# A liquid cell kept as a running sum in PSUM, with the state update moved to GpSimd

## The chip, the cores and the metric

The kernel runs on one core of a Trainium2 chip. The metric is the device time of one execution in microseconds (us), as the median of several runs.

## The reference, cut to what matters

The program is a two-layer transformer block on a sequence of 2048 tokens of 128 features. The change touches one stage of layer 0, the "liquid" cell after the attention: eight steps of a small recurrent cell, for all tokens at once.

```python
DT = 0.1
x = x + attn
ctx = attn.reshape(b * s, d)
xs = _ln(x, g1, b1).reshape(b * s, d)
vs = jnp.zeros_like(xs)
def step(carry, _):
    xs, vs = carry
    u = jnp.tanh(ctx @ w_ctx + xs @ w_x + b_inl)
    vn = vs + DT * (u - xs - vs)
    xn_ = xs + DT * vn
    return ((xn_, vn), None)
(xs, vs), _ = jax.lax.scan(step, (xs, vs), None, length=8)
x = x + xs.reshape(b, s, d)
```

## The kernel before, in words

The program is written engine by engine: each engine has its own instruction stream, and streams wait for one another only through semaphores (`wait_ge` before an instruction, `then_inc` on one). A stage is a function with a block of such streams; all engines meet at the end of a block.

Features lie on the 128 partitions and the 2048 tokens along the row, in NB = 4 blocks of QB = 512 columns, each as wide as one of the eight PSUM banks. In `liquid` the attention's output is `ctx_in` (`attended`), the normalised state is `xs` (`normed`), and `x2` and `dst` are both `h`. The stage `ln1_` comes before it and the stage `ln2_` after it; both are layer norms by `layer_norms`, whose TensorE stream also holds filler products (L570).

- TensorE computes `w_ctx` times `ctx_in` once for each block (L680); then in each of eight steps, block by block, it adds two float32 products in PSUM: the identity times the stored drive (L687) and `w_x` times the state (L688). A float32 product of 512 columns appears in the trace as two matmul records.
- ScalarE stores the drive with its bias (L695), then takes the tanh in place in PSUM (L699).
- VectorE has three operations a block and step: tanh minus state into `change` (L709), velocity times 0.9 plus change (L711, the velocity lies in PSUM and holds ten times the reference's), and state plus 0.01 times velocity (L714). At the end one operation adds the state to `h` (L717). Before the loop it clears the velocity (L703).
- GpSimd and the DMA queues do nothing in this stage. The loop over the steps is a loop of the machine (`Fori`).

A "unit" below is one block in one step: 4 x 8 = 32 units, in the order step by step, block by block. A block's next step needs that block's new state.

Of the kernel before, what the change touches and what calls it, by code (L numbers as in the profile page):

```python
# [12 lines left out]
F32 = mybir.dt.float32  # L13
BF16 = mybir.dt.bfloat16
F32R = mybir.dt.float32r
U32 = mybir.dt.uint32
ALU = mybir.AluOpType
ACT = mybir.ActivationFunctionType
# [24 lines left out]
P = 128; S = 2048; H = 16; HD = 8  # L43
QB = 512
NT = S//P
NB = S // QB
# [418 lines left out]
D = P  # L465
# [193 lines left out]
            head_rows.load_first(sp, 0)  # L659


def liquid(nc, tag, c, ctx_in, w_ctx, w_x, bias, xs, x2, dst):


    STEPS = 8
    with ExitStack() as ctx:
        sb = lambda n, s: ctx.enter_context(nc.sbuf_tensor(tag + n, s, F32))
        sem = c.semaphores.of(tag)
        drive = sb("drive", [P, S])
        change = sb("change", [P, 2, QB])  # L670
        u_ps = ctx.enter_context(nc.psum_tensor(tag + "u_ps", [P, NB, QB], F32))
        v_ps = ctx.enter_context(nc.psum_tensor(tag + "v_ps", [P, NB, QB], F32))
        s_drive_ps = sem("drive_product"); s_zero = sem("v_zeroed")
        s_pre = sem("before_tanh"); s_u = sem("u_ready"); s_change = sem("change_ready"); s_v = sem("v_ready"); s_xs = sem("xs_ready")
        block = ctx.enter_context(nc.Block())

        @block.tensor
        def _(pe):
            for b in range(NB):
                mm = pe.matmul(u_ps[:, b, :], w_ctx[:, :], ctx_in[:, b * QB:(b + 1) * QB], start=True, stop=True)  # L680
                mm.then_inc(s_drive_ps, 1)
            with pe.Fori(0, STEPS) as n:
                for b in range(NB):
                    cols = slice(b * QB, (b + 1) * QB)

                    pe.wait_ge(s_xs, n * NB + b + 1)
                    pe.matmul(u_ps[:, b, :], c.ident[:, :], drive[:, cols], start=True, stop=False)  # L687
                    pe.matmul(u_ps[:, b, :], w_x[:, :], xs[:, cols], start=False, stop=True).then_inc(s_pre, 1)  # L688

        @block.scalar  # L690
        def _(act):
            for b in range(NB):
                act.wait_ge(s_drive_ps, b + 1)

                act.activation(drive[:, b * QB:(b + 1) * QB], u_ps[:, b, :], ACT.Identity, bias=bias).then_inc(s_xs, 1)  # L695
            with act.Fori(0, STEPS) as n:
                for b in range(NB):
                    act.wait_ge(s_pre, n * NB + b + 1)
                    act.activation(u_ps[:, b, :], u_ps[:, b, :], ACT.Tanh).then_inc(s_u, 1)  # L699

        @block.vector
        def _(dve):
            dve.memset(v_ps[:, :, :], 0.0).then_inc(s_zero, 1)  # L703
            dve.wait_ge(s_zero, 1)
            with dve.Fori(0, STEPS) as n:
                for b in range(NB):
                    cols = slice(b * QB, (b + 1) * QB)
                    dve.wait_ge(s_u, n * NB + b + 1)
                    dve.tensor_tensor(change[:, b % 2, :], u_ps[:, b, :], xs[:, cols], ALU.subtract).then_inc(s_change, 1)  # L709
                    dve.wait_ge(s_change, n * NB + b + 1)  # L710
                    dve.scalar_tensor_tensor(out=v_ps[:, b, :], in0=v_ps[:, b, :], scalar=0.9, in1=change[:, b % 2, :],  # L711
                                             op0=ALU.mult, op1=ALU.add).then_inc(s_v, 1)
                    dve.wait_ge(s_v, n * NB + b + 1)
                    dve.scalar_tensor_tensor(out=xs[:, cols], in0=v_ps[:, b, :], scalar=0.01, in1=xs[:, cols],  # L714
                                             op0=ALU.mult, op1=ALU.add).then_inc(s_xs, 1)
            dve.wait_ge(s_xs, (STEPS + 1) * NB)
            dve.tensor_tensor(dst[:, :], x2[:, :], xs[:, :], ALU.add).then_inc(s_zero, 1)  # L717


def gelu_ffn(nc, tag, c, src, w1, b1, w2, b2, base, gain, x, norms):  # L720
# [1058 lines left out]
def adaln_kernel(nc, ins, out):  # L1779

    at, n_vec = vector_columns()
    with ExitStack() as ctx:
# [64 lines left out]
        with ExitStack() as own:  # L1847
            h = own.enter_context(nc.sbuf_tensor("h0", [P, S], F32))
            layer_norms(nc, "ln0_", c, [(x, h, mod(0, 1), mod(0, 0)), (h, normed, vec("g_attn"), vec("b_attn"))])
            await_loads(s_later, later)  # L1850
            causal_attention(0, normed, vec("qkv_b", 0), vec("qkv_b", 1), vec("qkv_b", 2), vec("out_b"), attended, c.one, h, h)
            layer_norms(nc, "ln1_", c, [(h, normed, vec("g1"), vec("b1"))])
            liquid(nc, "liq_", c, attended, w_ctx, w_x, vec("b_inl"), normed, h, h)
            layer_norms(nc, "ln2_", c, [(h, normed, vec("g2"), vec("b2"))])
            gelu_ffn(nc, "ffn_", c, normed, ff_w1, lambda f: vec("ff_b1", f), ff_w2, vec("ff_b2"), h, mod(0, 2), x,
                     [(x, attended, mod(0, 4), mod(0, 3)), (attended, normed, vec("ln1_w"), vec("ln1_b"))])
# [136 lines left out]
```

## Time and profile before

| | |
|---|---|
| Median of 3 runs | 2009.16 us (2008.94 to 2009.20) |
| The profiled execution | 2006.54 us, of which 2004.7 us are the span of the profile |
| Mean granted TensorE clock | 0.906 of full speed |
| Busy over the span | PE 1739.2, DVE 1290.1, ACT 1019.5, POOL 183.4 us |
| The liquid stage | from 542.5 us to 617.1 us of the span |

PE is TensorE, PEld its weight load, DVE VectorE, ACT ScalarE, POOL GpSimd. All positions are microseconds from the start of the span. In a timeline row the columns are start, duration, engine, line, operation, output<-input, shape and count; in brackets the idle time before it and what ended that. Where several instructions are merged (x4), the duration runs from the start of the first to the end of the last. A granted clock of 1.00 is 2.4 GHz and 0.50 is 1.2 GHz.

### The profile page before, as it was taken

To read this page: it belongs to the slowest core of one execution; us is meant where nothing else is said; L and a number is where in the kernel's file an instruction comes from. 1 tells how busy PE (TensorE), PEld (TensorE's weight loads), DVE (VectorE), ACT (ScalarE), POOL (GpSimd) and SP (SyncE) were. 2 spreads that over 40 slices of the span, in tenths; PEclk is the share of its full clock that TensorE was granted. 3 is DMA by queue.
4 is the path that set the end of the run, shared out by engine and by line. 5 is a ranking of instruction groups with operands and counts; after the bars stand their busy time and mean duration, and the time that the engine had idled before them with its cause. 6 is when DMAs were issued, how large, how long until landed. Compare 5 with 4: busy or idle time off the path is not lost. (4 is left out here: it accounts for less than half of the span.)

```text
span 2004.7 us, 30831 instructions
## 1 busy us (share of the span) xinstructions
PE 1739.2 (87%) x10621; PEld 802.4 (40%) x10621; DVE 1290.1 (64%) x3465; ACT 1019.5 (51%) x1702; POOL 183.4 (9%) x282
## 2 busy tenths in 40 slices
PE   5489999999897687799999997975899999995897
PEld 3222323232433433577777523331222222233565
DVE  2488989896494357566665333445898989946233
ACT  4247767677445553233334333342576767753442
POOL 0200000000000010000000151010000000010563
PEclk9679989899998799899999877995899999997898
DMA  3311111101100114000000000012111110025112
GB/s 118 90 48 36 41 41 46 36 28 35 46 0 0 37 58 124 23 1 1 1 1 1 1 0 0 0 40 68 45 55 45 43 50 23 23 69 167 37 42 90
DMA packets 60768, 80.77 MB, mean 40 GB/s; under 512 B 13472, under 2 KB 41688, under 8 KB 60312
## 3 DMA queue, kind: packets, MB, share of 16 engines
q1 hardware_dynamic: 57256, 72.12, 11.7%
q0 software_dynamic: 2496, 5.14, 0.9%
q8 instruction: 85, 1.39, 0.3%
q10 hardware_dynamic: 864, 1.57, 0.3%
q14 instruction: 67, 0.55, 0.1%
HBM read 45.56 MB, written 35.56 MB: 40 GB/s over the span
## 5 line engine op out<-in xcount | busy, mean ns | idle before, releaser
L375 ACT ACTIVATE att_probs<-att_s 128x1024 f32<-128x1024 f32 (+3 forms) x640 | 538.5, 900 | 305.1 <-PE att_s L413 194.8
L335 DVE TENSOR_REDUCE att_pmax<-att_p 128x1 f32<-128x512 f32 x768 | 484.6, 683 | 64.3 <-PE att_p L400 59.8
L400 PE MATMUL att_p<-kb,qb 64*128 64x512 bf16 (+3 forms) x1280 | 358.7, 380 | 47.0 <-DVE att_pmax L335 25.4
L432 PE MATMUL att_acc<-att_probs,vb 128*9 128x512 f32 (+3 forms) x2560 | 320.5, 555 | 0.0
L413 PE MATMUL att_s<-qb,kb 64*128 64x512 bf16 (+3 forms) x1280 | 274.3, 373 | 33.7 <-DMA qb<-att_turned 28.9
L400 PEld LDWEIGHTS att_p<-kb,qb 64*128 64x128 bf16 x1280 | 97.2, 95 | 410.6 <-DVE att_pmax L335 228.5
L334 DVE CUSTOM_DVE_ANT_0 att_masked<-att_p,consts 128x128 bf16<-128x128 f32 (+3 forms) x512 | 232.4, 485 | 38.2 <-PE att_p L400 36.9
L1220 ACT ACTIVATE moa_probs<-moa_s_ps,moa_negmax 128x512 f32<-128x512 f32 x128 | 87.9, 697 | 201.2 <-DVE moa_negmax L1190 201.2
L1161 PE MATMUL moa_acc<-moa_turned,values 128*128 128x128 f32 x1024 | 142.2, 282 | 4.7 <-DVE moa_turned L1180 3.0
L1139 PE MATMUL moa_s_ps<-keys,queries 128*128 128x512 f32 (+3 forms) x352 | 126.3, 483 | 16.1 <-PEq L1032 14.3
L1161 PEld LDWEIGHTS moa_acc<-moa_turned,values 128*128 128x128 f32 x1024 | 124.0, 191 | 31.2 <-DVE moa_turned L1180 25.4
L413 PEld LDWEIGHTS att_s<-qb,kb 64*128 64x128 bf16 x1280 | 72.9, 96 | 85.1 <-ACT att_probs L375 35.7
L417 PE MATMUL att_s<-consts_bf 64*128 64x128 bf16 x1024 | 89.8, 220 | 0.0
L309 POOL TENSOR_TENSOR att_split<-att_negmax,att_nothing 128x8 bf16<-128x8 f32 x64 | 12.8, 200 | 792.8 <-DVE att_negmax L339 792.8
L1188 DVE TENSOR_REDUCE moa_pmax<-moa_s_ps 128x1 f32<-128x512 f32 x128 | 82.2, 683 | 4.0 <-PE moa_s_ps L1143 3.0
L1196 DVE TENSOR_REDUCE moa_total<-moa_sums 128x1 f32<-128x4 f32 x32 | 5.0, 156 | 121.4 <-ACT moa_probs L1220 121.4
L1300 POOL TENSOR_TENSOR mo_routed<-queries,mo_mask 128x512 f32<-128x512 f32 x32 | 40.4, 1268 | 391.8 <-ACT mo_mask L1286 391.8
L417 PEld LDWEIGHTS att_s<-consts_bf 64*128 64x128 bf16 x1024 | 66.3, 96 | 23.5 <-issue 1.8
L1139 PEld LDWEIGHTS moa_s_ps<-keys,queries 128*128 128x128 f32 x352 | 57.1, 194 | 41.0 <-issue 30.2
L1153 PE MATMUL moa_turn_ps<-consts,moa_probs 128*128 128x128 f32 x512 | 71.7, 273 | 1.3 <-DVE moa_probs L1205 1.3
L432 PEld LDWEIGHTS att_acc<-att_probs,vb 128*9 128x9 f32 x2560 | 40.0, 89 | 79.0 <-issue 58.4
L1668 DVE TENSOR_TENSOR exp_hidden<-exp_silu,exp_b_ps 128x512 f32<-128x512 f32 x39 | 26.8, 688 | 67.1 <-PE exp_b_ps L1513 67.1
(312 smaller groups left out, 2333.1 us busy)
## 6 DMA issues: line engine op xcount, KB each, us to landing
o_parts<-att_o_sb SPq DMA_DIRECT2D x62, 256.0 KB, 2.5
band<-near_band SPq DMA_DIRECT2D x8, 512.0 KB, 4.3
exp_w_sb<-in_L_ffn_w SPq DMA_DIRECT2D x4, 1024.0 KB, 10.1
att_strips<-o_parts SPq DMA_DIRECT2D x12, 256.0 KB, 3.4
near<-band SPq DMA_DIRECT2D x16, 192.0 KB, 3.8
kb<-k_rows SPq DMA_DIRECT2D x28, 96.0 KB
qb<-q_rows SPq DMA_DIRECT2D x28, 96.0 KB
choice_rows<-in_empty_rows SPq DMA_DIRECT2D x1, 2515.5 KB, 10.2
```

The lines of the kernel that those rows point to most:

```text
L334: dve.tensor_tensor_reduce(masked[:, m%3, 0:w], p1[:, bank, 0:w], c.causal[:, QB-w:QB], 1.0, NEG, ALU.add, ALU.max, accum_out=place).then_ ...
L335: else: dve.tensor_reduce(place, p1[:, bank, 0:w], AX.X, ALU.max).then_inc(s_free, 1)
L375: act.activation(probs[:, x%N_PROBS, :, 0:w], s2[:, x%2, :, 0:w], ACT.Exp).then_inc(s_exp, 1)
L400: mm = pe.matmul(p1[:, bank, 0:w], qb[head(h), u, i*P:(i+1)*P], kb[head(h), u, k0:k0+w], start=True, stop=True)
L413: mm = pe.matmul(s2[:, e%2, h, 0:w], kb[head(h), u, t*P:(t+1)*P], qb[head(h), u, b*QB+f:(b+1)*QB], start=True, stop=True)
L417: mm = pe.matmul(s2[:, e%2, h, 0:P], c.ident_halves[head(h), part, :], c.mask_k[head(h), part, :], start=False, stop=True, skip_group_chec ...
L432: mm = pe.matmul(acc[strip:strip+HD+1, f:QB], vb[:, 2*n+h, t, :], probs[:, e%N_PROBS, h, 0:w], start=(t == 0 or (t == 1 and b > 0)), stop= ...
L1139: mm = pe.matmul(s_ps[:, k, a - k0:z - k0], q, keys[:, which, a:z], start=(a == k0), stop=True, skip_group_check=True)
L1153: mm = pe.transpose(turn_ps[:, k % 2, j * P:(j + 1) * P], probs[:, i % 2, k * QB + j * P:k * QB + (j + 1) * P], c.ident[:, :])
L1161: mm = pe.matmul(acc[:, i % 2, 0:P], values[:, 4 * k + j, :], turned[:, k, j * P:(j + 1) * P], start=(k == 0 and j == 0), stop=(k == C - 1 ...
L1188: dve.tensor_reduce(pmax[:, i % 2, k:k + 1], s_ps[:, k, :], AX.X, ALU.max).then_inc(s_max, 1)
L1220: act.activation(probs[:, i % 2, k * QB:(k + 1) * QB], s_ps[:, k, :], ACT.Exp, bias=negmax[:, i % 2:i % 2 + 1], accum_out=sums[:, i % 2, k ...
```

## The change

The tanh argument of each block now stays in its PSUM bank through all steps. Step 0 builds it from two products (`w_ctx` with `ctx_in`, `w_x` with `xs`); each later step adds `w_x`/100 times the velocity to it, because the state grows by just that (GAIN = 100: `state` holds a hundred times the reference's state, `speed` ten times its velocity, and state grows by `speed`). Ahead of it stands a bfloat16 product with an all-zero weight (`nothing`), which adds zero. Ten products of filler columns (`LIQUID_WARMERS`) open the stage.

ScalarE scales the weights (`w_small`) and the state once, takes the tanh with the bias as an operand into a ring of two PSUM banks (`target_ps`), and copies each new velocity into another ring of two PSUM banks (`speed_ps`). GpSimd adds the velocity to the state in SBUF. VectorE has two operations a unit: `speed` = `target_ps` - `pull`/100, and, two units behind, `pull` = `state` - 90 times `speed_ps`; in the last step the second is the addition to `h`, from two SBUF operands. The machine loop is written out. Removed are the stored drive (L680, L695 and the identity product L687), the three VectorE operations (L709, L711, L714), the clearing (L703) and the addition of whole rows (L717).

```diff
+LIQUID_WARMERS = 10
...
+    GAIN = 100.0
...
+        u_ps = ctx.enter_context(nc.psum_tensor(tag + "u_ps", [P, NB, QB], F32))
+        target_ps = ctx.enter_context(nc.psum_tensor(tag + "target_ps", [P, 2, QB], F32))
+        speed_ps = ctx.enter_context(nc.psum_tensor(tag + "speed_ps", [P, 2, QB], F32))
...
+        units = [(n, b) for n in range(STEPS) for b in range(NB)]
+        N = len(units)
...
         @block.tensor
         def _(pe):
+            for _ in range(LIQUID_WARMERS): pe.matmul(target_ps[:, 1, :], c.filler[:, 0:P], c.filler[:, :], start=True, stop=True).then_inc(s_warm, 1)
+            for u, (n, b) in enumerate(units):
+                cols = slice(b * QB, (b + 1) * QB)
+                if n == 0:
+                    pe.matmul(u_ps[:, b, :], w_ctx[:, :], ctx_in[:, cols], start=True, stop=False)
+                    pe.matmul(u_ps[:, b, :], w_x[:, :], xs[:, cols], start=False, stop=True).then_inc(s_u, 1)
+                else:
+                    if u == NB:
+                        pe.wait_ge(s_w, 1)
+                        pe.wait_ge(s_none, 1)
+                    pe.wait_ge(s_speed, u - NB + 1)
+                    pe.matmul(u_ps[:, b, :], nothing[:, :], c.filler[:, :], start=False, stop=True, skip_group_check=True)
+                    pe.matmul(u_ps[:, b, :], w_small[:, :], speed[:, b, :], start=False, stop=True, skip_group_check=True).then_inc(s_u, 1)
 
         @block.scalar
         def _(act):
+            act.activation(w_small[:, :], w_x[:, :], ACT.Copy, scale=1.0 / GAIN).then_inc(s_w, 1)
             for b in range(NB):
+                act.activation(state[:, b, :], xs[:, b * QB:(b + 1) * QB], ACT.Copy, scale=GAIN).then_inc(s_state, 1)
+            def copy_speed(u):
+                act.wait_ge(s_speed, u + 1)
+                if u >= 2: act.wait_ge(s_pull, u - 1)
+                act.activation(speed_ps[:, u % 2, :], speed[:, units[u][1], :], ACT.Copy).then_inc(s_copy, 1)
+            act.wait_ge(s_warm, LIQUID_WARMERS)
+            for u, (n, b) in enumerate(units):
+                act.wait_ge(s_u, u + 1)
+                if u >= 2: act.wait_ge(s_speed, u - 1)
+                act.activation(target_ps[:, u % 2, :], u_ps[:, b, :], ACT.Tanh, bias=bias).then_inc(s_target, 1)
+                if u >= 1 and u - 1 < N - NB: copy_speed(u - 1)
+
+        @block.gpsimd
+        def _(pool):
+            pool.memset(nothing[:, :], 0.0).then_inc(s_none, 1)
+            for u, (n, b) in enumerate(units):
+                if n == 0: pool.wait_ge(s_state, b + 1)
+                else: pool.wait_ge(s_pull, u - NB + 1)
+                pool.wait_ge(s_speed, u + 1)
+                pool.tensor_tensor(state[:, b, :], state[:, b, :], speed[:, b, :], ALU.add).then_inc(s_moved, 1)
 
         @block.vector
         def _(dve):
+            def pull_back(u):
+                n, b = units[u]
+                dve.wait_ge(s_moved, u + 1)
+                if n == STEPS - 1:
                     cols = slice(b * QB, (b + 1) * QB)
+                    dve.scalar_tensor_tensor(out=dst[:, cols], in0=state[:, b, :], scalar=1.0 / GAIN, in1=x2[:, cols],
+                                             op0=ALU.mult, op1=ALU.add).then_inc(s_dst, 1)
+                else:
+                    dve.wait_ge(s_copy, u + 1)
+                    dve.scalar_tensor_tensor(out=pull[:, b, :], in0=speed_ps[:, u % 2, :], scalar=-0.9 * GAIN, in1=state[:, b, :],
+                                             op0=ALU.mult, op1=ALU.add).then_inc(s_pull, 1)
+            for u, (n, b) in enumerate(units):
+                dve.wait_ge(s_target, u + 1)
+                if n == 0:
+                    dve.tensor_tensor(speed[:, b, :], target_ps[:, u % 2, :], xs[:, b * QB:(b + 1) * QB], ALU.subtract).then_inc(s_speed, 1)
+                else:
+                    dve.wait_ge(s_pull, u - NB + 1)
+                    dve.scalar_tensor_tensor(out=speed[:, b, :], in0=pull[:, b, :], scalar=-1.0 / GAIN, in1=target_ps[:, u % 2, :],
+                                             op0=ALU.mult, op1=ALU.add).then_inc(s_speed, 1)
+                if u >= 2: pull_back(u - 2)
+            for u in range(N - 2, N): pull_back(u)
```

## Rows read from the trace of the kernel before

**Rows 1.** The profile page, its first line

```profile
span 2004.7 us, 30831 instructions
```

**Rows 2.** Busy time by stretch: engines' busy us (instructions), clock, DMA share, GB/s

```profile
542.40:548.80 6.40, 6.29 (x15) 2.96 (x16) 1.76 (x1) 4.61 (x6) 0.00 (x0) 1.00 0.01 3
548.80:614.76 65.96, 58.19 (x122) 20.95 (x120) 63.72 (x96) 27.02 (x38) 0.00 (x0) 0.98 0.00 0
```

**Rows 3.** Groups of instructions, 540.7 to 617.3: busy us, mean ns | idle before

```profile
L711 DVE SCALAR_TENSOR_TENSOR liq_v_ps<-liq_v_ps,liq_change 128x512 f32<-128x512 f32 x32 | 22.4, 700 | 1.1
L714 DVE SCALAR_TENSOR_TENSOR normed<-liq_v_ps,normed 128x512 f32<-128x512 f32 x32 | 22.1, 692 | 1.1
L709 DVE TENSOR_TENSOR liq_change<-liq_u_ps,normed 128x512 f32<-128x512 f32 x32 | 21.8, 681 | 4.1 <-ACT liq_u_ps L699 4.1
L699 ACT ACTIVATE liq_u_ps<-liq_u_ps 128x512 f32<-128x512 f32 x32 | 18.6, 582 | 33.3 <-PE liq_u_ps L688 33.2
...
L695 ACT ACTIVATE liq_drive<-liq_u_ps,vectors 128x512 f32<-128x512 f32 x4 | 2.7, 687 | 2.0 <-PE liq_u_ps L680 2.0
```

**Rows 4.** Timeline of the liquid stage: its start, one unit, its end

```profile
542.50 3.67 PE L680 MATMUL liq_u_ps<-attended,w_ctx 128*128 128x512 f32 x8 [1.12 <-PEq L560]
...
546.92 1.28 ACT L699 ACT_TABLE_LOAD   x1
...
548.83 0.69 DVE L709 TENSOR_TENSOR liq_change<-liq_u_ps,normed 128x512 f32<-128x512 f32 x1 [4.09 <-ACT liq_u_ps L699]
...
563.38 1.12 PE L687 MATMUL liq_u_ps<-liq_drive,consts 128*128 128x512 f32 x2
...
564.34 1.02 PE L688 MATMUL liq_u_ps<-normed,w_x 128*128 128x512 f32 x2
...
565.40 0.58 ACT L699 ACTIVATE liq_u_ps<-liq_u_ps 128x512 f32<-128x512 f32 x1 [1.43 <-PE liq_u_ps L688]
...
614.79 2.29 DVE L717 TENSOR_TENSOR h<-h,normed 128x2048 f32<-128x2048 f32 x1
```

**Rows 5.** Timelines elsewhere: runs of like instructions on DVE, ACT and PE

```profile
300.74 3.67 DVE L335 TENSOR_REDUCE att_pmax<-att_p 128x1 f32<-128x512 f32 x6
...
539.17 1.50 ACT L546 ACTIVATE ln_tokens<-ln_token_ps,ln_shift,ln_rstd 128x128 f32<-128x128 f32 x4 [0.44 <-DVE ln_shift L530]
...
538.42 1.46 PE L570 MATMUL ln_unused_ps<-consts 128*128 128x512 bf16 x6
```

**Rows 6.** Groups of ACT over the whole span

```profile
L631 ACT ACTIVATE part_h<-qkv_full 128x512 bf16<-128x512 f32 x16 | 10.1, 630 | 7.2 <-DVE qkv_full L619 6.8
...
L554 ACT ACTIVATE normed<-ln_back_ps,vectors 128x512 f32<-128x512 f32 x12 | 9.4, 786 | 0.2
```

**Rows 7.** Timeline of the stage with GpSimd products (L1300), in layer 0

```profile
1138.55 4.95 POOL L1300 TENSOR_TENSOR mo_routed<-queries,mo_mask 128x512 f32<-128x512 f32 x4 [359.26 <-ACT mo_mask L1286]
...
1144.68 0.60 ACT L1286 ACTIVATE mo_mask<-mo_first_ps 128x512 f32<-128x512 f32 x1 [4.17 <-PE mo_first_ps L1256]
...
1145.35 1.27 POOL L1300 TENSOR_TENSOR mo_routed<-queries,mo_mask 128x512 f32<-128x512 f32 x1 [1.85 <-ACT mo_mask L1286]
```

**Rows 8.** VectorE's line beside those products: duration min/median/max ns

```profile
L1311 DVE COPY_PREDICATED mo_routed<-mo_second_ps,queries x32: 695/736/747, 1139.8 to 1212.5; 128x512 f32<-128x512 uint32 x32
```

**Rows 9.** Timeline at the attention's end: POOL and DVE together, DVE alone

```profile
512.66 1.27 POOL L315 TENSOR_TENSOR att_strips<-att_strips 128x512 f32<-128x512 f32 x1 [6.79 <-DMA att_strips<-o_parts]
512.73 1.75 DVE L361 SCALAR_TENSOR_TENSOR h<-attended,consts,h 128x512 f32<-128x512 f32 x1
...
526.62 0.75 DVE L361 SCALAR_TENSOR_TENSOR h<-attended,consts,h 128x512 f32<-128x512 f32 x1
```

**Rows 10.** PE alone by stretch: busy us, granted clock, DMA share, GB/s

```profile
557.00:560.00 3.00, 3.00 (x8) 1.00 0.00 0
...
612.00:615.00 3.00, 0.00 (x0) 0.58 0.00 0
617.40:620.00 2.60, 2.59 (x9) 0.50 0.00 0
```

More of the change, by code:

```diff
@@ L668, in liquid @@
         sem = c.semaphores.of(tag)
-        drive = sb("drive", [P, S])
-        change = sb("change", [P, 2, QB])
-        u_ps = ctx.enter_context(nc.psum_tensor(tag + "u_ps", [P, NB, QB], F32))
-        v_ps = ctx.enter_context(nc.psum_tensor(tag + "v_ps", [P, NB, QB], F32))
-        s_drive_ps = sem("drive_product"); s_zero = sem("v_zeroed")
-        s_pre = sem("before_tanh"); s_u = sem("u_ready"); s_change = sem("change_ready"); s_v = sem("v_ready"); s_xs = sem("xs_ready")
+        state = sb("state", [P, NB, QB])
+        speed = sb("speed", [P, NB, QB])
+        pull = sb("pull", [P, NB, QB])
+        nothing = ctx.enter_context(nc.sbuf_tensor(tag + "nothing", [P, P], BF16))
+        w_small = sb("w_small", [P, D])
+        u_ps = ctx.enter_context(nc.psum_tensor(tag + "u_ps", [P, NB, QB], F32))
+        target_ps = ctx.enter_context(nc.psum_tensor(tag + "target_ps", [P, 2, QB], F32))
+        speed_ps = ctx.enter_context(nc.psum_tensor(tag + "speed_ps", [P, 2, QB], F32))
+        s_w = sem("weights_scaled"); s_state = sem("state_ready"); s_u = sem("u_ready"); s_target = sem("target_ready")
+        s_pull = sem("pull_ready"); s_speed = sem("speed_ready"); s_moved = sem("state_moved"); s_copy = sem("speed_copied"); s_none = sem("zeros_ready"); s_warm = sem("warmed"); s_dst = sem("dst_ready")
+        units = [(n, b) for n in range(STEPS) for b in range(NB)]
+        N = len(units)
         block = ctx.enter_context(nc.Block())
@@ L678, in _ @@
         def _(pe):
[L679 to L688, printed above, removed]
+            for _ in range(LIQUID_WARMERS): pe.matmul(target_ps[:, 1, :], c.filler[:, 0:P], c.filler[:, :], start=True, stop=True).then_inc(s_warm, 1)
@@ L690, in _ @@
         @block.scalar
         def _(act):
+            act.activation(w_small[:, :], w_x[:, :], ACT.Copy, scale=1.0 / GAIN).then_inc(s_w, 1)
             for b in range(NB):
[L693 to L699, printed above, removed]
+                act.activation(state[:, b, :], xs[:, b * QB:(b + 1) * QB], ACT.Copy, scale=GAIN).then_inc(s_state, 1)
@@ L701, in _ @@
+        @block.gpsimd
[6 more added lines that the diff above has]
+                pool.tensor_tensor(state[:, b, :], state[:, b, :], speed[:, b, :], ALU.add).then_inc(s_moved, 1)
         @block.vector
         def _(dve):
-            dve.memset(v_ps[:, :, :], 0.0).then_inc(s_zero, 1)
@@ L704, in _ @@
-            dve.wait_ge(s_zero, 1)
-            with dve.Fori(0, STEPS) as n:
-                for b in range(NB):
+            def pull_back(u):
+                n, b = units[u]
+                dve.wait_ge(s_moved, u + 1)
+                if n == STEPS - 1:
                     cols = slice(b * QB, (b + 1) * QB)
[L708 to L715, printed above, removed]
@@ L716, in _ @@
-            dve.wait_ge(s_xs, (STEPS + 1) * NB)
-            dve.tensor_tensor(dst[:, :], x2[:, :], xs[:, :], ALU.add).then_inc(s_zero, 1)
+                    dve.scalar_tensor_tensor(out=dst[:, cols], in0=state[:, b, :], scalar=1.0 / GAIN, in1=x2[:, cols],
[4 more added lines that the diff above has]
+                                             op0=ALU.mult, op1=ALU.add).then_inc(s_pull, 1)
```

## The prediction, made before the changed kernel ran

> **What bounds the kernel now.** I read the table of busy time by stretch first, because the change touches one stage only. Between the first VectorE operation of the liquid loop and its last, VectorE is busy 63.72 of 65.96 us, for 96 operations, while TensorE's records are pipelined and ScalarE is busy 27 us [rows 2]. So inside the stage VectorE sets the pace. The groups say with what: three operations a unit of 681, 700 and 692 ns, of which only the first waits for anything to speak of, 4.1 us in all and nearly all of it once, at the start [rows 3]. 65.96 / 32 units = 2.06 us a unit. The timeline then gives the frame: TensorE starts at 542.50, the first VectorE operation at 548.83, and the addition of whole rows ends at 614.79 + 2.29 = 617.08 [rows 4]. Everything the change can do lies between 542.5 and 617.1; what follows starts when that addition ends, so a shorter stage moves all that follows by the same amount.
>
> **The change, part by part.** I work out when the new stage ends, in the old trace's time.
>
> *Its start.* Ten bfloat16 filler products come first: six of them span 1.46 us [rows 5], and with 0.39 us for one record that is 0.214 us apart, so 2.14 us, and TensorE is free at 544.64. A float32 product is two records: eight records take 3.67 us and two take 1.02 us [rows 4], so records are (3.67 - 1.02) / 6 = 0.44 us apart and one lasts 0.58 us. Step 0 has two products a unit, four records or 1.76 us: the first is done at 544.64 + 3 x 0.44 + 0.58 = 546.54, the fourth 5.28 us later at 551.82. ScalarE meanwhile makes the scaled weights and four copies of the state: five instructions of at most 0.63 us (the copy from SBUF to SBUF in [rows 6]) and a table load of 1.28 us [rows 4], done by 542.5 + 3.15 + 1.28 = 546.9. Should the load come only after the first wait, it costs 1.28 us at the first unit and nothing at the fourth, since TensorE spaces them by 1.76 us. So the start costs what TensorE's order costs. Unit 4, the first of the new kind, needs one filler product and one float32 product, 0.21 + 0.88 = 1.10 us: 551.82 + 1.10 = 552.92. The tanh now has a bias operand. An activation with two such operands takes 786 ns [rows 6], one with one 687, one without 582 [rows 3], so I take 0.10 for it and 0.68 for the tanh. A handoff between engines is 0.04 to 0.07 us: TensorE to ScalarE 0.04 (565.36 to 565.40) and ScalarE to VectorE 0.05 (548.78 to 548.83) [rows 4], ScalarE to GpSimd 0.07 (1145.28 to 1145.35) [rows 7]. So `speed` of unit 4 starts at 552.92 + 0.04 + 0.68 + 0.05 = 553.7. The old VectorE clearing at L703 was hidden, so its removal gains nothing.
>
> *One unit.* From unit 4 to unit 31 there are 27 periods. Each engine bounds the period from below:
> - VectorE has two operations with one PSUM operand each, 0.68 to 0.70 us alone [rows 3]. They don't wait for the one before them, and six such independent operations span 3.67 us, 0.60 us apart [rows 5]: 1.20 us. The old ones waited for each other twice a unit, so they stood 0.69 apart.
> - GpSimd has one addition of 128x512: 1.27 us alone, and four ready ones span 4.95 us, 1.23 us apart [rows 7].
> - TensorE 1.10 us as above, if its clock stays.
> - ScalarE has a tanh of 0.68 and a copy from SBUF to PSUM, which the trace doesn't show. It lies between 582 ns, PSUM to PSUM [rows 3], and 630, SBUF to SBUF [rows 6]; I take 0.61. Ready ones overlap: four of 456 ns span 1.50 us [rows 5], 0.11 us less each than end to end. So 1.07 us.
>
> None of these is the longest; a cycle is. `speed_ps` has two banks, so the copy of a unit waits for the `pull` two units earlier; the next tanh stands behind that copy on ScalarE; the `speed` after it waits for the tanh, and the next `pull` of that parity follows it. That round covers two units: 0.05 + copy 0.61 - 0.11 + tanh 0.68 + 0.05 + `speed` 0.60 + `pull` 0.70 = 2.58, or 1.29 us a unit. I take 1.29. From below it is 1.23 (GpSimd, if the round is shorter than its rows say). From above it is all of it laid end to end with the longest rows: handoffs 0.07 twice, both activations 0.79, both VectorE operations 0.70, 3.12 or 1.56 us a unit.
>
> The waits for a block's next step are covered: from `speed` to the same block's next `speed` by way of TensorE it is (565.40 - 563.38 = 2.02 for two products [rows 4], less about 0.7) 1.4 + 0.04 + 0.68 + 0.05 + 0.70, about 2.9 us, and by way of GpSimd 0.07 + 1.27 + 0.05 + 0.70 + 0.70, about 2.8. Four periods are 5.2.
>
> So `speed` of unit 31 starts at 553.7 + 27 x 1.29 = 588.5.
>
> *Its end.* `speed` 0.70, handoff 0.07, GpSimd's last addition 1.27, handoff 0.05, addition to `h` 0.75 [rows 9]: 591.3. The old 2.29 us at L717 are gone into this. But the last step's operations read two SBUF operands, and there the trace shows a price: the same operation takes 0.75 us alone and 1.75 when a GpSimd addition has started 0.07 us before it, ending 0.55 us after that addition ends [rows 9]. Three of the four meet an addition. The first delays `speed` of unit 31 by up to 1.0 us, the others can hold back the last addition, 0 to 2.7 us in all; I take 1.4, so the stage ends at 592.7.
>
> The Trainium skill, "SBUF — State Buffer", section "Who interferes with whom", says that a VectorE instruction with two SBUF inputs and a GpSimd instruction that reads SBUF exclude each other for a whole instruction, and one with a single SBUF input doesn't. The stretched operation just told agrees with the first half. By its second half the 27 periods would be free of this, as taken.
>
> *Sum.* 617.1 - 592.7 = 24.4 us. The span goes from 2004.7 [rows 1] to 1980.3, and the profiled execution from 2006.54 to 1982.1. The median stood 2.6 us above that execution; the same 24.4 us off it give 1984.8 us. With 1.23 a unit (-1.6) and no collision at the end (-1.4) it is 1981.8; with 1.56 a unit (+7.3) and the full collision (+1.3), 1993.4.
>
> *After it.* TensorE's clock was 1.00 while the loop ran, 0.58 over 612 to 615, where it has no instruction left, and 0.50 as `ln2_` began [rows 10]. In the new stage TensorE's last product is about 585 and `ln2_` begins near 593, so I expect `ln2_` at the low level again and no gain or loss there.
>
> **The rivals.**
>
> *A. TensorE falls to its low clock level inside the steps.* In the old loop it had a record every 0.44 us, 1.76 of every 2.06 us, and the clock read 1.00 [rows 10]; now it would have 1.10 of every 1.29, but a fifth of that with zero weights, which no row shows. At half speed a unit is 2.20 us and TensorE the bound: 553.7 + 27 x 2.20 + 2.8 for the end = 615.9, 1.2 us saved: 2008.0. Against: its idle time between units falls, from 0.30 to 0.19 us. 4 in 100.
>
> *B. VectorE and GpSimd keep each other out in every unit.* This one ends slower. If operations with one SBUF operand also met the exclusion seen in the last part, a unit would be 1.23 + 1.20 = 2.43 us, and the stage would end at 553.7 + 65.6 + 2.8 = 622.1, 5.0 us later: 2014.2. It decides from 2.24 us a unit on. For it: the stretched operation [rows 9]. Against: beside GpSimd's additions, a VectorE operation with one PSUM and one SBUF operand took 695 to 747 ns over 32 of them, and none was stretched [rows 8], and GpSimd's kept their 1.23 us spacing [rows 7]. 4 in 100.
>
> The Trainium skill, "Perfetto Trace Analysis", section "Optimizing Scalar/DVE Operations", warns that moving work between VectorE and GpSimd might not help as they share a read port. By that rule it is this rival.
>
> *C. ScalarE paces the stage with nothing overlapped,* each copy and tanh waiting afresh, and more than the 1.56 us a unit worked out above, up to 1.9: 27 x 0.61 = 16.5 us on top, 2001. For it: two waits stand before most of its instructions, and it has the longest round. Against: no row has a handoff over 0.07. 6 in 100.
>
> **How the numbers follow.** The forecast, a period between 1.23 and 1.56, gets 86 in 100: 1984.8 us. Its bounds are 1981.8 and 1993.4; the upper needs every row at its worst at once, so the range is 1981 to 1992. A, B and C lie outside it with 14 in 100. This kernel's measurement can tell about 0.2%, 4 us, from no change. The forecast and C are faster, 0.92; A is the same, 0.04; B slower, 0.04.
>
> **What would show it.** In the changed profile: 28 units after step 0 at one `speed` every 1.29 us; VectorE with two operations of 0.70 a unit and small gaps ended by ScalarE; GpSimd's additions 1.27 us each and gaps of 0.05; tanh 0.68, copies 0.61; clock 1.00 from 543 to 585; VectorE operations over 1 us only among the last four; the stage 50 us long instead of 74.6. The prediction is wrong if the period is over 1.6, if GpSimd or VectorE records are stretched in the middle of the stage, or if the clock drops there.

## The result, and the profile after

| | before | after |
|---|---|---|
| median, measured side by side | 2014.12 us (20 runs, 1999.54 to 2043.86) | 2016.23 us (20 runs, 1985.16 to 2027.58) |
| profiled execution | 2006.54 us | 2017.56 us |
| liquid stage (first product to the end of the last addition) | 542.50 to 617.08 [rows 4], 74.6 us | 543.05 to 593.29, 50.2 us |
| `mo_` stage (first VectorE operation to the first of `g2_` behind it) | 89.1 us | 116.0 us |

By medians the change gains nothing; the forecast of 1984.8 us, with 1981 to 1992, missed. The ratio of after to before is 0.9913, with a 95% interval of 0.9886 to 0.9941; it leaves out the slow runs of each kernel, over 1.5% above its fastest, and the medians of the table don't. The stage that the change touches is 24.3 us shorter; another stage, 520 us behind it, is 26.9 us longer in the profiled run, and the rest of this text is about why. The profiled executions are 11.0 us apart because three more stages were longer as well: the attention ahead of `mo_` by 2.5 us, `moe` by 3.2 and the attention of the second layer by 3.3 (see "Open" below).

First the stage itself: the groups of instructions of the changed kernel between 553 and 589 us. They answer to [rows 3].

```profile
L726 POOL TENSOR_TENSOR liq_state<-liq_state,liq_speed 128x512 f32<-128x512 f32 x29 | 36.8, 1289 | 1.2
...
L747 DVE SCALAR_TENSOR_TENSOR liq_speed<-liq_pull,liq_target_ps 128x512 f32<-128x512 f32 x27 | 18.5, 684 | 1.4
L739 DVE SCALAR_TENSOR_TENSOR liq_pull<-liq_speed_ps,liq_state 128x512 f32<-128x512 f32 x27 | 18.4, 683 | 0.0
L716 ACT ACTIVATE liq_target_ps<-liq_u_ps,vectors 128x512 f32<-128x512 f32 x28 | 18.0, 644 | 0.2 <-DVE liq_speed L747 0.2
L711 ACT ACTIVATE liq_speed_ps<-liq_speed 128x512 f32<-128x512 f32 x26 | 15.6, 601 | 3.1 <-DVE liq_pull L739 2.9
```

Both VectorE operations last 684 and 683 ns and none is stretched. The only wait that repeats is ScalarE's copy on a `pull`: 2.9 us, 0.21 in every second unit. GpSimd shows no idle time either, so the groups alone don't tell which of the two sets the pace. The timeline of the same kernel shows one round:

```profile
569.92 0.60 ACT L711 ACTIVATE liq_speed_ps<-liq_speed 128x512 f32<-128x512 f32 x1 [0.21 <-DVE liq_pull L739]
...
570.45 0.64 ACT L716 ACTIVATE liq_target_ps<-liq_u_ps,vectors 128x512 f32<-128x512 f32 x1
...
571.13 0.69 DVE L747 SCALAR_TENSOR_TENSOR liq_speed<-liq_pull,liq_target_ps 128x512 f32<-128x512 f32 x1
...
571.73 0.68 DVE L739 SCALAR_TENSOR_TENSOR liq_pull<-liq_speed_ps,liq_state 128x512 f32<-128x512 f32 x1
...
572.51 0.60 ACT L711 ACTIVATE liq_speed_ps<-liq_speed 128x512 f32<-128x512 f32 x1 [0.21 <-DVE liq_pull L739]
```

Copy, tanh, `speed`, `pull`, and the next copy that waits for it: 572.51 - 569.92 = 2.59 us for two units. The end of the stage, same view; the first row is one addition to `h`, the last is three of them without a pause:

```profile
588.50 0.85 DVE L735 SCALAR_TENSOR_TENSOR h<-liq_state,h 128x512 f32<-128x512 f32 x1
589.27 0.67 DVE L747 SCALAR_TENSOR_TENSOR liq_speed<-liq_pull,liq_target_ps 128x512 f32<-128x512 f32 x1
589.87 3.42 DVE L735 SCALAR_TENSOR_TENSOR h<-liq_state,h 128x512 f32<-128x512 f32 x3
```

Now the other stage. In `mo_` TensorE makes for each of 32 units two products that pick rows (L1289) and one float32 product (L1296; in the kernel before L1256 and L1263). Its first VectorE operation and the first of `g2_` behind it, in the timeline of the changed kernel:

```profile
1117.54 0.73 DVE L1344 COPY_PREDICATED mo_routed<-mo_second_ps,queries 128x512 f32<-128x512 uint32 x1 [12.38 <-POOL mo_routed L1333]
...
1233.56 0.42 DVE L963 COPY g_logits<-g_logit_ps 128x256 f32<-128x256 f32 x1 [10.85 <-PE g_logit_ps L924]
```

The busy time by stretch of the changed kernel over this stage; its columns are as in [rows 2]:

```profile
1104.00:1108.00 4.00, 3.38 (x16) 3.39 (x17) 1.16 (x2) 0.42 (x1) 0.00 (x0) 0.57 0.00 0
1108.00:1117.00 9.00, 8.12 (x48) 4.68 (x47) 0.00 (x0) 2.49 (x6) 0.76 (x1) 1.00 0.00 0
1117.00:1121.00 4.00, 2.76 (x5) 1.08 (x5) 2.21 (x3) 0.83 (x2) 4.00 (x4) 0.65 0.02 4
1121.00:1141.00 20.00, 20.00 (x28) 3.94 (x27) 4.40 (x6) 3.58 (x6) 7.79 (x7) 0.50 0.00 0
1193.00:1213.00 20.00, 20.00 (x31) 5.30 (x30) 5.34 (x8) 5.54 (x11) 7.25 (x7) 0.50 0.00 1
1217.00:1224.00 7.00, 3.28 (x13) 1.48 (x11) 2.56 (x14) 3.85 (x10) 0.00 (x0) 0.99 0.00 0
```

TensorE's granted clock falls in the first microseconds, while the stage's pipeline fills and TensorE has five instructions in 4 us, and then reads 0.50 (1.2 GHz) for 99 us, from 1118 to 1217, nearly the whole stage, though TensorE's records fill all 20 us of a stretch. The kernel before falls at the same place, but comes back after 41 us (1142 to 1182): 0.50 between 1160 and 1180, and 0.94 over the 20 us that follow.

```profile
1160.00:1180.00 20.00, 20.00 (x27) 4.75 (x28) 5.49 (x8) 3.69 (x7) 7.91 (x7) 0.50 0.00 0
1180.00:1200.00 20.00, 20.00 (x57) 6.40 (x56) 10.79 (x31) 9.68 (x18) 12.89 (x11) 0.94 0.00 1
```

The row from 1121 to 1141 also shows that TensorE is the engine that sets the pace there: VectorE is busy 4.40 of the 20 us, ScalarE 3.58 and GpSimd 7.79.

### The profile page after: what moved, and what is told of

The parts are those of the page before. It is cut to its first block and busy times, and to the rows that moved or that the text cites. A ratio compares the mean times of both kernels' runs of the same rounds, so it can differ in the third digit from the quotient of the medians.

```text
span 2015.7 us, 30799 instructions
## 1 busy us (share of the span) xinstructions
PE 1752.2 (87%) x10595; PEld 804.8 (40%) x10595; DVE 1262.9 (63%) x3431; ACT 1028.0 (51%) x1724; POOL 225.1 (11%) x315
## 5 line engine op out<-in xcount | busy, mean ns | idle before, releaser
L413 PEld LDWEIGHTS att_s<-qb,kb 64*128 64x128 bf16 x1280 | 73.6, 96 | 84.7 <-ACT att_probs L375 34.6
L1344 DVE COPY_PREDICATED mo_routed<-mo_second_ps,queries 128x512 f32<-128x512 uint32 x32 | 23.4, 732 | 74.9 <-PE mo_second_ps L1289 61.5
## 6 DMA issues: line engine op xcount, KB each, us to landing
exp_w_sb<-in_L_ffn_w SPq DMA_DIRECT2D x4, 1024.0 KB, 10.5
```

Of the source, the lines that this page charges most:

```text
L413: mm = pe.matmul(s2[:, e%2, h, 0:w], kb[head(h), u, t*P:(t+1)*P], qb[head(h), u, b*QB+f:(b+1)*QB], start=True, stop=True)
```

## The experiments

Theory 1 was that the change does what was worked out, and that the length of `mo_` is settled run by run by the clock, whatever the liquid stage is. Theory 2 was that the change itself makes what follows slower. All times of a stage below are read from the timelines as in the table above. e4 to e9 have one execution each, so only their stages are read, and not their times.

**e1 and e2: `mo_` kept at the high clock, before and after.** In TensorE's loop over the units of `mo_`, in both kernels:

```diff
+                if i < 4:
+                    for _ in range(8): pe.matmul(o_ps[:, 1, :], c.filler[:, 0:P], c.filler[:, :], start=True, stop=True)
```

> The kernel before, with 32 bfloat16 filler products added on TensorE at the start of the `mo_` stage (eight after the first pick of each of its first four units), where its clock fell to 0.50 in the trace of before and in that of after. Theory 1 (the liquid stage gained what was forecast, and the loss behind it is the clock that the `mo_` stage happens to fall into, run by run, whatever the liquid stage is): the clock stays 1.00 through `mo_`, the stage takes about 66 us (89.1 less 49.9 us of low clock at 1.57 instead of 2.96 us a unit) and the kernel about 23 us less than its own profiled 2006.5, near 1983, with the runs closer together than the 44 us of before. Theory 2 (the change itself slows what follows) says the same of this kernel; the pair with the next run tells them apart.

> The changed kernel with the same 32 filler products at the start of `mo_`. Theory 1: `mo_` takes about 66 us at clock 1.00, as in e1, and this kernel is 24 us faster than e1, near 1959, with small scatter. Theory 2: the difference to e1 stays at about 9 us (the difference of the means of before and after) or up to 17, because other stages behind the liquid stage (the attention of layer 1 +3.3 us, `moe` +3.2 us in the profiled runs) are slower with the change in every run.

Measured: e1 1998.19 us (1992.91 to 2004.43), e2 1973.91 us (1969.65 to 1975.26). The difference is 24.28 us; the liquid stages differ by 74.5 - 50.2 = 24.3. That they agree to 0.1 us is luck: the five runs of e1 lie 12 us apart and those of e2 6, by means the difference is 25.1 us, and its 95% interval, worked out from these ten runs, is 19 to 31. Busy time by stretch of e1 over its `mo_`, then of e2:

```profile
1145.00:1200.00 55.00, 54.95 (x158) 16.85 (x158) 27.36 (x54) 23.42 (x43) 37.42 (x30) 1.00 0.00 1
```

```profile
1121.00:1141.00 20.00, 20.00 (x52) 5.35 (x51) 8.62 (x12) 6.21 (x11) 13.14 (x11) 1.00 0.00 0
```

At clock 1.00 TensorE gets through 52 instructions in 20 us, against 28 at 0.50 after and 27 before. `mo_` takes 73.6 us in both, not the 66 that I had expected: I had counted 49.9 us at the low clock, where the clock of before reads 0.50 over 41, and had left out the time that the fillers take. The fillers also hold back the stage's first VectorE operation: it starts 3.7 us behind the first GpSimd operation instead of 1.3. Counted from that GpSimd operation `mo_` goes from 90.4 to 77.3 us, so it gave e1 13 us and not 23; up to it the attention stage took 327.8 instead of 325.4 us, and the `moe` stage behind took 93.1 instead of 89.0, so that e1 is 8 us below the execution profiled before. Two kernels that differ in the change alone, with `mo_` made alike, differ by what the stage gained, as far as these runs tell. Theory 2 had 9 to 17, below the interval.

**e3: the changed kernel again**, without an edit, on the chip of e1 and e2.

> The changed kernel once more, unchanged, for its scatter on this chip beside the others. Theory 1: times in two groups, near 1985 to 1998 and 2009 to 2028, each group about 24 us below a group of before (1999 to 2018 and 2030 to 2044), and the profile's `mo_` stage is the one that differs: 89 us in a run of the lower group, 116 us in one of the upper. Theory 2: the liquid stage again 50 us, and the stages behind it longer in fast and in slow runs alike.

Six runs: 1981.81, 1985.37, and four from 2011.33 to 2017.62; before on the same chip, two of eleven at 2003.08 and 2003.62 and nine from 2036.20 to 2043.12. The profiled run was one of the lower two, and its liquid stage is the same 50.2 us, but `mo_` 89.3 instead of 116.0. The busy time by stretch of e3, at the places that answer to 1104 and 1121 above, and over 20 us behind the return of its clock:

```profile
1099.00:1103.00 4.00, 3.11 (x26) 2.87 (x27) 2.53 (x6) 0.38 (x1) 0.00 (x0) 1.00 0.00 0
...
1116.00:1136.00 20.00, 20.00 (x28) 4.38 (x28) 4.76 (x7) 4.18 (x7) 7.78 (x7) 0.50 0.00 0
...
1155.00:1175.00 20.00, 20.00 (x58) 6.20 (x56) 12.12 (x33) 10.80 (x21) 13.92 (x11) 1.00 0.00 0
```

The same program, on the same chip, takes either way. The profiles also show what goes ahead of it. In the run of after the clock reads 0.57 over 1104 to 1108, about 13 us ahead of `mo_`; in e3 it reads 1.00 there. In nine profiles without the fillers in `mo_` this sorts all: no such dip in before, e3, e4, e8 and e9, and `mo_` takes 88.8 to 89.3 us; a dip in after, e5, e6 and e7, and it takes 116.0. With the fillers (e1, e2, e10 with the dip, e11 and e12 without) it is 73.6 each time. The dip is not a mark of the new stage: of the two profiles with the old liquid stage e1 has it, and of the twelve with some form of the new one six have it. What makes the dip in one run and not in another was not tried, nor whether the dip is what makes the low stretch long or only goes along with it.

**e4: without the product with zero weights.**

```diff
-                    pe.matmul(u_ps[:, b, :], nothing[:, :], c.filler[:, :], start=False, stop=True, skip_group_check=True)
```

> The changed kernel without the product with zero weights in front of each product of steps 1 to 7 (28 records less of 0.21 us; the result is the same sum). If that product is what keeps TensorE's clock up in the liquid stage, the clock falls to 0.50 within it, TensorE's unit goes from 0.88 to 1.76 us, and the stage from 50.2 to about 50 + 27 x 0.4 = 61 us. If the clock stays up without it, the period stays at 1.297 us, since the round of ScalarE and VectorE sets it and not TensorE, and the stage ends at the same time within 0.5 us.

The stage took 50.2 us and the period stayed at 1.297 us. The product costs nothing and gives nothing.

**e5 and e6: what sets the period.** e5 leaves out the addition for half of each block's columns, e6 leaves half of `speed_ps` with old data:

```diff
-                pool.tensor_tensor(state[:, b, :], state[:, b, :], speed[:, b, :], ALU.add).then_inc(s_moved, 1)
+                pool.tensor_tensor(state[:, b, 0:256], state[:, b, 0:256], speed[:, b, 0:256], ALU.add).then_inc(s_moved, 1)
```

```diff
-                act.activation(speed_ps[:, u % 2, :], speed[:, units[u][1], :], ACT.Copy).then_inc(s_copy, 1)
+                wide = QB if u < 2 else QB // 2
+                act.activation(speed_ps[:, u % 2, 0:wide], speed[:, units[u][1], 0:wide], ACT.Copy).then_inc(s_copy, 1)
```

> The changed kernel with GpSimd's addition cut to half of the columns (the other half of the state is left out; everything else as it was). In the changed kernel the period is 1.297 us a unit, and two things fit it: the round of ScalarE and VectorE over two units (2.60 in the timeline: copy to tanh 0.54, tanh 0.64, handoff 0.03, `speed` 0.61, `pull` 0.68, handoff 0.10), or GpSimd, whose additions stand 1.29 apart with no idle time. If the round sets it, the period stays 1.30 and GpSimd is idle about half of the time. If GpSimd sets it, the period falls to about 1.20, VectorE's two operations, and the stage is 27 x 0.09 = 2.4 us shorter.

> The changed kernel with ScalarE's copy of `speed` cut to half of the columns from the third unit on (the other half stays old data). The copy falls from 0.60 to about 0.33 us. If the round sets the period, it falls by half of that, to about 1.20 at the floor of VectorE or 1.23 at GpSimd's. If GpSimd sets it at 1.29, it stays.

In e5 GpSimd is idle for 23.9 us; the first row is its group, the others two `speed` of the same parity from the timeline:

```profile
L726 POOL TENSOR_TENSOR liq_state<-liq_state,liq_speed 128x256 f32<-128x256 f32 x32 | 23.9, 748 | 23.9 <-DVE liq_speed L747 15.4 <-DVE liq_speed L744 8.4
```

```profile
566.21 0.69 DVE L747 SCALAR_TENSOR_TENSOR liq_speed<-liq_pull,liq_target_ps 128x512 f32<-128x512 f32 x1
...
568.80 0.69 DVE L747 SCALAR_TENSOR_TENSOR liq_speed<-liq_pull,liq_target_ps 128x512 f32<-128x512 f32 x1
```

2.59 us for two units, as in after: GpSimd doesn't set the period. In e6 the copies take 0.39 us and the period falls to 1.196, VectorE's two operations of 0.60. So the round sets it. Two copies of the same parity with the tanh, `speed` and `pull` between them, in e6:

```profile
566.02 0.39 ACT L712 ACTIVATE liq_speed_ps<-liq_speed 128x256 f32<-128x256 f32 x1 [0.23 <-DVE liq_pull L740]
...
566.35 0.64 ACT L717 ACTIVATE liq_target_ps<-liq_u_ps,vectors 128x512 f32<-128x512 f32 x1
...
567.04 0.67 DVE L748 SCALAR_TENSOR_TENSOR liq_speed<-liq_pull,liq_target_ps 128x512 f32<-128x512 f32 x1
...
567.64 0.68 DVE L740 SCALAR_TENSOR_TENSOR liq_pull<-liq_speed_ps,liq_state 128x512 f32<-128x512 f32 x1
...
568.41 0.39 ACT L712 ACTIVATE liq_speed_ps<-liq_speed 128x256 f32<-128x256 f32 x1 [0.23 <-DVE liq_pull L740]
```

The stage of e6 gains nothing, though (50.9 us). Its first new `speed` came 1.7 us later than in after (12.81 instead of 11.12 us behind the first product; its ten filler products took 524 instead of 378 ns, in part at the low clock), and at the end GpSimd, four additions of which span 4.98 us in the loop, 1.23 apart (one lasts 1.29), has fallen behind the period: the four last additions to `h` took 1503 ns each instead of 1105. GpSimd's bound lies just under the round's.

**e7: `pull` with two SBUF operands.** The copies of `speed` are gone with it.

```diff
-                if u >= 1 and u - 1 < N - NB: copy_speed(u - 1)
-                    dve.wait_ge(s_copy, u + 1)
-                    dve.scalar_tensor_tensor(out=pull[:, b, :], in0=speed_ps[:, u % 2, :], scalar=-0.9 * GAIN, in1=state[:, b, :],
+                    dve.scalar_tensor_tensor(out=pull[:, b, :], in0=speed[:, b, :], scalar=-0.9 * GAIN, in1=state[:, b, :],
```

> The changed kernel with `pull` reading `speed` from SBUF instead of ScalarE's copy of it in PSUM; the copies are gone. `pull` then has two SBUF operands in every unit, as only the last four operations had before. If it is two SBUF operands that VectorE cannot read while GpSimd adds (rival B for such operations), `pull` stretches from 0.68 to over 1 us in most units and a unit takes near 1.27 + 0.75 = 2.0 us or more, the stage about 70. If the stretching at the end of the stage has another cause, ScalarE's work falls to 0.65 a unit, its round is gone, and the period is 1.23 to 1.29.

The groups of e7:

```profile
L725 POOL TENSOR_TENSOR liq_state<-liq_state,liq_speed 128x512 f32<-128x512 f32 x32 | 52.8, 1687 | 6.8 <-DVE liq_speed L742 6.8
L737 DVE SCALAR_TENSOR_TENSOR liq_pull<-liq_speed,liq_state 128x512 f32<-128x512 f32 x28 | 32.4, 1156 | 0.0
...
L745 DVE SCALAR_TENSOR_TENSOR liq_speed<-liq_pull,liq_target_ps 128x512 f32<-128x512 f32 x28 | 18.9, 674 | 0.0
```

`pull` goes from 683 to 1156 ns and GpSimd's addition from 1301 (its mean over all 32 of after) to 1687, while `speed`, with one SBUF operand, stays. A unit takes 1.677 us, the stage 60.9. That is rival B's mechanism, for two-SBUF operands alone, at less than the 2.0 us expected: 1.677 is `speed` spaced 0.60 plus a `pull` of 1.08.

**e8: the addition on VectorE, GpSimd without work.**

```diff
+            def move(u):
+                n, b = units[u]
+                if n == 0: dve.wait_ge(s_state, b + 1)
+                else: dve.wait_ge(s_pull, u - NB + 1)
+                dve.wait_ge(s_speed, u + 1)
+                dve.tensor_tensor(state[:, b, :], state[:, b, :], speed[:, b, :], ALU.add).then_inc(s_moved, 1)
...
+                if u >= 1: move(u - 1)
                 if u >= 2: pull_back(u - 2)
```

> One part of the change undone: the addition of `speed` to `state` goes to VectorE, between `speed` and `pull`; GpSimd has no work in the stage. VectorE then has 0.60 + 0.60 + 0.75 = 1.95 us a unit, so the stage takes about 50.2 + 27 x 0.65 = 68 us less some 2 us of collisions at its end, and of the 24.3 us that the stage gained about 8 are left: the sum in PSUM by itself gains little, and the gain is GpSimd's working beside VectorE. If GpSimd's work cost VectorE something in every unit (rival B), this run would lose less.

The stage took 64.0 us: 10.5 of the 24.3 us are left, more than the 8 expected, since the addition, too, takes its place in 0.60 us and not 0.75. A unit takes 1.798 us, three operations 0.60 apart. The groups of e8:

```profile
L730 DVE TENSOR_TENSOR liq_state<-liq_state,liq_speed 128x512 f32<-128x512 f32 x32 | 21.8, 681 | 0.0
...
L736 DVE SCALAR_TENSOR_TENSOR h<-liq_state,h 128x512 f32<-128x512 f32 x4 | 2.6, 680 | 0.0
```

With GpSimd still, operations with two SBUF operands take 681 and 680 ns, and the four last additions are not stretched (1105 in after). So two things made the gain: 10.5 us that are left without GpSimd, and 13.8 from GpSimd's working beside VectorE. Of the 10.5, 7.0 are the spacing of the operations (27 units of 1.798 instead of 2.06), 2.8 the start (the first VectorE operation of unit 4 stands 11.8 instead of 14.6 us behind the first product), and the rest the end.

**e9: no filler products in the stage at all**, e4 with `LIQUID_WARMERS = 0`.

> The kernel of e4 without the ten filler products at the start of the stage as well, so TensorE has nothing but the sum's own products. If the clock stays at 1.00 the first unit is ready 2.1 us earlier (ten products 0.214 us apart), and the stage is 50.3 - 2.1 = about 48.2 us. If the low activity lets the clock fall in the stage (rival A), TensorE's product takes 1.76 instead of 0.88 us, the period goes from 1.30 to at least 1.76 while it lasts, and the stage up to 12 us longer.

The stage took 48.15 us, as expected of a clock that stays up. The busy time by stretch:

```profile
560.00:580.00 20.00, 17.34 (x32) 4.47 (x30) 19.13 (x32) 18.11 (x32) 19.26 (x16) 1.00 0.00 0
```

**e10: another last step**, on top of e2. In step 7, instead of `speed`, GpSimd's addition and the addition to `h` (`pull` of step 6 gets the factor 0.9 / 0.99):

```diff
+                if n == STEPS - 1:
+                    dve.wait_ge(s_pull, u - NB + 1)
+                    dve.scalar_tensor_tensor(out=dst[:, cols], in0=pull[:, b, :], scalar=0.99 / GAIN, in1=x2[:, cols],
+                                             op0=ALU.mult, op1=ALU.add).then_inc(s_dst, 1)
+                    dve.wait_ge(s_dst, b + 1)
                 dve.wait_ge(s_target, u + 1)
...
+                    dve.scalar_tensor_tensor(out=dst[:, cols], in0=target_ps[:, u % 2, :], scalar=1.0 / GAIN, in1=dst[:, cols],
+                                             op0=ALU.mult, op1=ALU.add).then_inc(s_speed, 1)
```

> The kernel of e2 with another last step: VectorE makes `x2` plus the known part of the state ahead (two SBUF operands, when GpSimd has nearly no work left), and one operation with a PSUM operand adds the last target; GpSimd's last four additions and the four additions behind them are gone. In the changed kernel the last three of these took 3.42 us, from 589.87 to 593.29, behind the last `speed`, which began at 589.27. If the collision of two-SBUF-operand operations with GpSimd is what makes that tail long, the stage is some 3 us shorter (47.3 instead of 50.3) and the kernel about 3 us faster than the next run. If the tail is not what the stage ends on, nothing changes.

> The kernel of e2 again, beside the last one on the same chip: near 1974 us, with all runs within some 6 us, as in e2.

e10 took 1973.69 us (ratio to before 0.9766, 0.9706 to 0.9825), e11 1973.43 (0.9775, 0.9716 to 0.9834): no difference. The stage is 49.6 us, 0.6 shorter and not 3. The timeline of e10 where its last step begins:

```profile
588.85 1.27 POOL L727 TENSOR_TENSOR liq_state<-liq_state,liq_speed 128x512 f32<-128x512 f32 x1
...
589.22 1.45 DVE L741 SCALAR_TENSOR_TENSOR h<-liq_pull,h 128x512 f32<-128x512 f32 x1
...
590.70 0.69 DVE L752 SCALAR_TENSOR_TENSOR h<-liq_target_ps,h 128x512 f32<-128x512 f32 x1
...
591.48 0.66 ACT L716 ACTIVATE liq_target_ps<-liq_u_ps,vectors 128x512 f32<-128x512 f32 x1 [0.91 <-DVE h L752]
```

The first of the new operations meets GpSimd's addition after all (1.45 us instead of 0.68), and stands ahead of the operation that frees a bank of `target_ps`: ScalarE's tanh waits 0.91 us for it. The collision moved from the end into the loop's chain. The others of that kind, with no addition beside them, took 0.68.

**e12: e9 with the fillers of e2 in `mo_`**, both edits as above.

> The two things that helped in one kernel: e9 (no filler products and no product with zero weights in the liquid stage) with the 32 filler products of e2 at the start of `mo_`. The stage takes 48.2 us as in e9 and `mo_` 73.6 as in e2, so the kernel is 2.1 us faster than e2 and e11 (1973.9 and 1973.4), near 1971.5, about what their scatter of some 6 us lets one see.

1972.24 us (1965.65 to 1976.18), with a stage of 48.1 and `mo_` of 73.6 us; before, in the same rounds, 2037.79 us (2005.94 to 2042.48). Against 1973.91 and 1973.43 of e2 and e11 the 2.1 us are not to be told from the scatter. All of e2, e10, e11 and e12 were below every run of both kernels, down to the fastest of after, 1981.81.

## Why the prediction was wrong, and where it was right

- **The start: right.** `speed` of unit 4 was put 553.7 - 542.5 = 11.2 us behind the stage's first product; it was 554.17 - 543.05 = 11.12. The table load came after ScalarE's first wait, as the less kind of two cases, and cost nothing behind TensorE's order.
- **The period: right, and for the reason given.** 1.29 forecast, 1.297 measured over 20 units; e5 and e6 show that the two-unit round sets it. Its own terms were a little off and made up for each other: the tanh 644 instead of 680 ns (the rows of 687 and 582 that its 0.10 for the bias was read from differ in the output's place too, SBUF and PSUM), the handoffs from `pull` to the copy 0.10 instead of 0.05. That the sum fits to 0.01 us is in part luck. GpSimd's spacing was 1.29 beside it, not the 1.23 of a run of ready operations [rows 7], since it was fed at that pace (e5: half the addition, the same period); fed faster, in e6, it was 1.23.
- **The end: right.** `speed` of unit 31 at 46.2 us from the first product (46.0 forecast), the end at 50.24 (592.7 - 542.5 = 50.2). The three last additions met GpSimd's and took 3.42 us together. The 1.4 us for such meetings was picked near the middle of 0 to 2.7; that the end came out so close is luck.
- **`ln2_`: right.** It began at the low clock in both kernels (0.50 over 593.6 to 596.6, and [rows 10]).
- **The rivals.** A: the clock read 1.00 over the whole loop, in after, and even in e9, with TensorE's records at 17.34 of 20 us; not seen. B: not for one SBUF operand (684 and 683 ns beside GpSimd's additions; the operations of GpSimd in [rows 7] and beside [rows 8], which the prediction calls additions, are products), but there for two, at 1.677 us a unit (e7 against after). The Trainium skill, "SBUF — State Buffer", section "Who interferes with whom", makes just this difference, and here both halves of it have a number: 683 against 1156 ns. C: period 1.297, not 1.56 and more.
- **What failed: "a shorter stage moves all that follows by the same amount", and the sum that takes 24.4 us off the median.** The stage gave 24.3. But all that follows is not one fixed amount of time: the sum puts a change of `mo_` at nothing, and `mo_` takes 89 us in some runs of the changed kernel and 116 in others, by when TensorE's clock comes back, and 73.6 if it doesn't fall while the units run (e1, e2).

  The kernel before was profiled with 89 us only; that its times part in the same way is read from its clock and from e1. Over the experiments its runs above 2028 us have a mean granted clock of 0.886 to 0.894 and the others 0.901 to 0.907 (after: 0.881 to 0.891 in its upper group, 0.894 to 0.906 in its lower); and with `mo_` held at the high clock none of five runs was above 2004.43, where nine of eleven of before were above 2036 on the same chip.

  Over all rounds before was measured 54 times, 26 of them between 1999.5 and 2017.9 (median 2010.7) and 28 between 2028.4 and 2043.9 (2039.4); after 26 times, 10 between 1981.8 and 1998.0 (1989.6) and 16 between 2009.3 and 2027.6 (2017.6). Group against group that is 21 to 22 us. In the 20 runs of the result before had 5 in its upper group and after 12, which is how a gain of 24 us became a loss of 2; over all rounds the shares are 52 and 62 in 100, and on one chip before had 9 of 11 and after 4 of 6. Whether the change makes the long way likelier is not settled by this: 5 and 12 of 20 is a difference that chance alone gives about once in twenty, the shares of before alone went from 5 of 11 on one chip to 9 of 11 on two others, and e1 and e2 can't tell, since their fillers take both ways away.

  The three runs shown with the kernel before, 0.3 us apart, lay all in one group, and the range was built from the terms of one stage; the low clock in `mo_` stood in the trace of before and was not read. Had the two lengths of `mo_` gone into it, its upper end would have been 27 us higher, 1992 + 27 = 2019; but the other length could not be read from that one trace, only that there was a low stretch of 41 us that might last otherwise.

The Trainium skill, "TensorE: Matmul & The Clock Gate", section "What's actually happening", says that the same kernel runs a different number of products at the low clock from run to run, and puts what warming up costs under 1% of a typical span. The runs agree with the first: 41 and 99 us at the low clock in `mo_`. The second is said of warming up at a kernel's start; what one stage in the middle costs here is 27 us of some 2000, 1.3%, between two runs of one kernel.

**Open.** Group against group the gain is 2 to 3 us less than 24.3. These groups mix chips. The attention of the second layer took 468.3 to 475.4 us in twelve profiles with some form of the new stage and 468.2 and 466.3 in two without, so a loss of a few us there would fit; the medians of e1 and e2, 24.28 apart, don't show it. Two profiles without the change don't settle it. `moe` took 88.9 to 89.2 us in before, e3, e6, e8 and e9 and 91.7 to 93.4 in the others, e1 with the old liquid stage among them, so its two lengths are not the change's. The attention ahead of `mo_`, up to the first GpSimd operation there, took 327.5 to 328.1 us in the profiles with the dip and 325.1 to 326.7 in those without; with it the long way costs some 29 us, and the two groups stand 28 (after) and 29 us (before) apart. It was not tried what makes the dip ahead of `mo_`.

## What to carry to other kernels

A gain in one stage is read off the end-to-end time only if the stages behind it repeat: ahead of a forecast, look for stretches in which the granted clock is low while TensorE's records are full, since such a stretch can end at another time in the next run, and put its cost into the range. To measure a small change, first hold such a stage at one clock in both kernels (32 filler products took `mo_`, counted from its first GpSimd operation, from 90 or 117 us to 77, and brought the difference of the medians to that of the stages within the scatter). And beside a busy GpSimd, give VectorE's operations one operand in PSUM: it was worth 10.6 us of this stage (e7 against after).

## What the runs showed of the hardware

- TensorE's clock, once at 0.50 in `mo_`, stayed there though TensorE's records fill the time (28 to 31 instructions in each 20 us), for 41 us in five profiles and for 99 in four; with eight filler products in each of the first four units it read 1.00 while the units ran (e1, e2, e10 to e12).
- An addition of 128x512 on GpSimd took 1687 instead of 1301 ns on average when VectorE read two operands in SBUF beside it, so both engines lose; VectorE's operation took 1156 instead of 683.
- Independent VectorE operations of 128x512 stand 0.60 us apart though each lasts 0.68, and those with two operands in SBUF do so as well when GpSimd is still (e8).
- A product with zero weights ahead of a float32 product, 28 of 0.39 us in the loop, changed neither period nor clock (e4).
